# A graph network on one core: five steps of an aggregate moved ahead of a raw piece, and norms that scale and split half by half

### What is the reference?

```python
def layernorm(x): return (x - mean(x)) / sqrt(var(x) + 1e-5)
def net0(h): m = adj @ h;  return tanh(concat([h, m]) @ W1 + b1) @ W2 + b2
def net1(h): return adj @ (h @ weight) + bias
def net2(h):
    h = h @ W_embed
    for i in range(3): h = relu(adj @ (h @ Wl[i] + bl[i]))
    return (h @ W_proj + b_proj) * nodemask
def net3(h):
    for W, b in ((W0, b0), (W1, b1), (W2, b2)): h = relu(adj @ (h @ W + b))
    return (h @ Wout + bout) * nodemask
for net in (net0, net1, net2, net3): x = layernorm(x + net(x))
```

### Which lines change?

On TensorE the first five steps of the aggregate (1, 0) of the first pair are issued between step 12 and the rest of the aggregate (0, 1), ahead of its last raw piece; `stage` then starts that aggregate at step 5. On VectorE `scale` splits each half right behind scaling it, where before both halves were scaled and then both split; this holds for every norm with a split behind it, in all four pairs.

```diff
+EARLY_STEPS = 5
-            def scale(k, s, u):
+            def scale(k, s, u, rounded=False):
...
                     dve.wait_ge(ln_rstd[s], n_node(k, h, u))
                     nc.vector.tensor_tensor(half_of(spare if k == 7 else xn[s], h), y(s, h), per_node(ln_d[s], h),
                                             ALU.mult).then_inc(ln_scaled[s], 1)
+                    if rounded:
+                        split_stat(s, u, k + 1, features_of(xn[s], k + 1, h), h)
 
             def norm(k, s, u):
 
                 shift(k, s, u)
-                scale(k, s, u)
-                if k < 7 and (k + 1, s) not in ON_RAW:
-                    for h in range(2):
-                        split_stat(s, u, k + 1, features_of(xn[s], k + 1, h), h)
+                scale(k, s, u, k < 7 and (k + 1, s) not in ON_RAW)
...
                 first, second = DENSE_AT[k0, s0]
-                aggregate(k, s, u, 0, first)
+                aggregate(k, s, u, EARLY_STEPS if (k, s) == (1, 0) and begins(u) else 0, first)
                 first_dense(k0, s0, u0)
...
-            aggregate(0, 1, 0, 4, None)
+            aggregate(0, 1, 0, 4, 12)
+            aggregate(1, 0, 0, 0, EARLY_STEPS)
+            aggregate(0, 1, 0, 12, None)
             pe.wait_ge(ones_set, 4)
```

### What did one profiled run look like?

How to read it: one execution, slowest core, us unless ns; L and a number is a source line. 1 busy time by engine, 2 the same in 40 slices (tenths; PEclk the granted TensorE clock), 3 DMA queues, 4 the chain that set the end, 5 groups by cost and what they waited for, 6 DMA issues and landing times.

```text
span 715.1 us, 9973 instructions
## 1 busy us (share of the span) xinstructions
PE 703.2 (98%) x4230; PEld 533.8 (75%) x4230; DVE 305.2 (43%) x532; ACT 274.5 (38%) x451; POOL 115.7 (16%) x113
## 2 busy tenths in 40 slices
PE   7899999999999999999999999999999999999997
PEld 3368888887656888888665788888855588888886
DVE  6584214314657313232665622242275652133214
ACT  5554213514554312432545432253255452124212
POOL 0262001000346000100126400100023520010000
PEclk9999999999999999999999999999999999999999
DMA  9624000000605200000340700000043000000000
GB/s 348 247 106 175 1 0 1 1 1 14 252 16 198 83 0 1 1 1 0 118 149 16 280 1 1 1 0 1 1 139 140 4 1 0 1 1 1 1 0 31
DMA packets 10252, 41.70 MB, mean 58 GB/s; under 512 B 2272, under 2 KB 3040, under 8 KB 6112
## 3 DMA queue, kind: packets, MB, share of 16 engines
q1 hardware_dynamic: 10208, 41.06, 15.8%
HBM read 38.96 MB, written 2.10 MB: 57 GB/s over the span
## 4 chain that ended last, share of the span: by engine, by line
PE 95%; DMA 3%; DVE 1%; ACT 1%; SPq 0%; issue 0%; DVEq 0%
PE agg L1010 69%; PE agg L969 6%; PE den L879 4%; PE agg L879 4%; PE agg L982 4%; DMA raw<-adj_t 3%; PE den L866 3%; PE den L853 2%; PE agg L1027 1%; PE den L892 1%; PE agg L904 1%; PE den L904 0%; DVE a_lo L643 0%; ACT a_hi L463 0%; SPq L300 0%
## 5 line engine op out<-in xcount | busy, mean ns | idle before, releaser
L1010 PE MATMUL agg<-a_hi,stat 128*128 128x512 f32 x1056 | 335.0, 393 | 0.0
L1010 PEld LDWEIGHTS agg<-a_hi,stat 128*128 128x128 f32 x1056 | 195.8, 188 | 47.2 <-issue 8.1
L1010 PE MATMUL agg<-a_lo,stat 128*128 128x512 f32 x560 | 219.0, 391 | 0.0
L1010 PEld LDWEIGHTS agg<-a_lo,stat 128*128 128x128 f32 x560 | 105.1, 188 | 25.2 <-issue 3.2
L498 ACT ACTIVATE work<-agg 128x512 f32<-128x512 f32 x70 | 41.8, 597 | 178.0 <-PE agg L1010 177.9
L1010 PE MATMUL agg<-a_hi,xstat 128*128 128x512 f32 x256 | 101.2, 396 | 0.0
L1010 PE MATMUL agg<-a_lo,xstat 128*128 128x512 f32 x256 | 100.6, 393 | 0.0
L643 DVE TENSOR_TENSOR a_lo<-raw,a_hi 128x2048 fp32r<-128x2048 f32 x32 | 73.0, 2288 | 24.5 <-ACT a_hi L463 24.3
L666 DVE TENSOR_TENSOR work<-den,const 128x512 f32<-128x512 f32 x32 | 22.2, 692 | 142.2 <-PE den L879 142.2
L418 POOL TENSOR_TENSOR xn<-xn,spare 128x512 f32<-128x512 f32 x16 | 36.0, 2249 | 274.3 <-DVE xstat L649 274.3
L570 ACT ACTIVATE stat<-work 128x512 fp32r<-128x512 f32 x64 | 40.5, 633 | 88.2 <-DVE work L666 88.2
(11 more groups left out here) (84 smaller groups left out, 608.9 us busy)
## 6 DMA issues: line engine op xcount, KB each, us to landing
raw<-adj_t SPq DMA_DIRECT2D x32, 1024.0 KB, 6.5
x_in<-x SPq DMA_DIRECT2D x8, 256.0 KB, 5.7
node_in<-x_feat SPq DMA_DIRECT2D x16, 128.0 KB, 5.9
out<-spare SPq DMA_DIRECT2D x7, 256.0 KB, 2.1
const<-consts SPq DMA_DIRECT2D x1, 704.0 KB, 5.6
spare<-weights SPq DMA_DIRECT2D x1, 192.0 KB, 2.8
const<-consts SPq DMA_DIRECT2D x1, 129.0 KB, 11.6
work<-weights SPq DMA_DIRECT2D x1, 128.0 KB, 3.3
```

The lines of the kernel that those rows point to most:

```text
L1010: ins = nc.tensor.matmul(agg[s][:, cols(h)], stationary[:, c, at], src[s][:, c, cols(h)], start=(c == 0 and i == 0), stop=(c == CH - 1 and ...
```

### What were the times without the change?

| | |
|---|---|
| time, median of 3 runs | 716.66 us (716.02 to 716.88) |
| the profiled execution: time, span | 716.89 us, 715.1 us |
| TensorE matmul busy | 703.2 us (98%) |
| TensorE weight load busy | 533.8 us (75%) |
| VectorE busy | 305.2 us (43%) |
| ScalarE busy | 274.5 us (38%) |
| GpSimd busy | 115.7 us (16%) |
| chain that ended last | PE 95%, DMA 3%, DVE 1%, ACT 1% |
| the core's mean granted clock | 0.998 |

### What did the forecast say?

The prediction took TensorE, busy 98% of the span, to bound the kernel; 0.3 + 0.9 + 0.3 + 0.4, less the small gain, was given as about 1.6 us, hence 718.2 us, range 716.8 to 719.6.

### Did it help?

The edit cost 0.64% of the run time.

| | before | after |
|---|---|---|
| time, median of 6 runs each | 716.86 us | 721.49 us |
| range of the runs | 716.02 to 717.51 us | 721.26 to 721.65 us |
| the profiled execution's span | 715.1 us | 719.8 us |
| TensorE matmul busy | 703.2 us | 705.0 us |
| chain that ended last: PE, DVE, ACT, DMA | 95, 1, 1, 3% | 89, 4, 3, 2% |

The ratio is 1.0064, 95% interval 1.0054 to 1.0074: the change costs 4.6 us. In this trace every line of the kernel's functions stands one further down on VectorE, ScalarE and GpSimd (L738 is now L739, L649 is L650, L484 is L485).

A forecast was written before the change was run, and what follows sets the result against it.

The forecast's parts named there:

- the lift of network 2: First pair: feature split slips about 1.65 us, TensorE stalls about 0.9 us; three later pairs: 0.1 us each.
- the start: Five moved steps (1.35 us) ahead of the first round's last raw piece: gain 0 to 0.1 us, against 0.3 us added.
- the length of the norm: Each half runs scale, 0.50 us hand-over and rounding, split: 2.50 us instead of 1.63, VectorE 0.87 us later behind each norm.
- the restart: Restarting TensorE after the four stalls, one in each pair, may add 0.1 us each, 0.4 us in the sum.
- only one delay of 0.87: Three later pairs: a single norm's VectorE delay counts against TensorE's slack of 0.97 and 0.78 us, costing 0.1 us each.
- the addition: GpSimd's addition at the start may stretch the first half's split; pre-layer then about 0.5 us later, half counted, 0.3 us.
- The terms 0.3, 0.9, 0.3 and 0.4: GpSimd's addition at the start, the first pair's stall, the three later pairs' stalls, and TensorE's restarts; summed to about 1.6 us.

### Why was the prediction right in direction and wrong in size?

The forecast was 718.2 us, slower (with a chance of one half for slower by over 0.2%), at most 719.6; the kernel took 721.49 us against 716.86.

**The cause.** Nearly all of the loss comes from the norms' new order: with the new order alone the kernel took 721.02 us against 716.52 (ratio 1.0061), with the moved steps alone 717.47 (1.0020), and with the new order undone behind the networks 1 and 2, and all else as changed, 717.10 (1.0006). VectorE takes its instructions in the order of the program. When both halves were scaled first, the second scaling ran while ScalarE rounded the first half. With scale and split of one half together, VectorE idles 0.48 us for each rounding, and ScalarE in turn idles 0.82 us for the second scaling; both come out of a norm 0.9 us later. TensorE feels it at the lifts, the dense layers that open the networks 2 and 3 and need both engines. Of the 4.64 us by which it was late in the end, it lost 1.16 us and 3 x 0.17 us at the lift of network 2 in the first slot, 3 x 0.7 us at that of network 3 in the first slot, and 0.59 us at the start, which the moved steps cost.

**Right: the length of the norm.** The prediction had VectorE 0.87 us later behind each norm, from the hand-over of 0.50 us that now stands in both halves; 0.90 us were measured (2.53 us instead of 1.63).

**Nearly right: the lift of network 2.** The prediction had VectorE's feature split 1.65 us late in the first pair, behind two norms, and a stall of 0.9 us, with 0.1 us for the restart; it came 2.42 us late by its start, 0.6 us of which are the start's own delay, and the stall cost 1.16 us. In each later pair it had a stall of 0.1 us and 0.1 us of restart; 0.17 to 0.18 us were measured.

**Wrong: the places in the sum ended at that lift.** In the three later pairs the prediction counted "only one delay of 0.87", against the slack of network 2's lift: only the norms behind network 1 were followed to a place where TensorE waits. The delay behind the norm of network 2 was put at nothing, and it cost 2.1 us, the largest part of the miss. That norm, of the second slot, stands on VectorE and ScalarE just ahead of the work for the first slot's lift of network 3. There VectorE has no adjacency split in its way, and before it was idle for 1.58 us ahead of its feature split; but what it waits for is ScalarE. ScalarE has to round the second half, then load the tanh table (1.28 us), then copy and move the features, without idle time up to TensorE's lift. In the first pair the load starts at 126.42 instead of 123.73 us and the first move at 128.92 instead of 126.39. TensorE was 1.78 us late just ahead of that lift, so beside it ScalarE was 0.91 us late at the load and 0.75 us at the move, the two feature copies having taken 1.07 us instead of 1.23. TensorE starts 0.15 us behind the end of the first move, which takes 0.62 us. Before, that would have been at about 127.16, and TensorE came at 127.33, a slack of 0.17 us. 0.75 less 0.17 is 0.58 us, and 0.58 us were lost at the first matmul, and 0.12 us more behind it. The last pair, which has no tanh left to load a table for, lost nothing there. With the table load moved behind the lift, and everything else as changed, the three stalls vanished and the kernel took 718.81 us (1.0038), although VectorE's splits were just as late. The Trainium skill (ScalarE: Activation LUTs, What ACT_TABLE_LOAD costs) has 1283 ns for the load and 1380 ns for a drain with it. The load agrees with the trace's 1.28 us. Of a drain nothing is seen here: the feature copies begin 1.4 us after the last rounding, and the measurement decides.

**Wrong in a small way: the addition.** The terms 0.3, 0.9, 0.3 and 0.4 make 1.9 us, less a gain of at most 0.1 us 1.8, and not the 1.6 us of the prediction. The same places measured 0.59, 1.16 and 0.52 us, together 2.27.

**The start: the mechanism right, half of its size.** The prediction expected no gain from the moved steps, as the small dense layer behind the last raw piece (the pre-layer) waits for ScalarE's copies of that piece and for a feature load. It gave half a chance to GpSimd's addition holding up the split that the steps need, with 0.5 us for it; so it counted 0.3. The addition did: the split is on record from 25.32 and the addition from 25.34, the addition took its usual 1.09 us, and the split 1.39 us instead of 0.42. The raw piece moved by 0.8 us and TensorE left the start 0.59 us late. With the addition held back the split took 0.42 us and the kernel 716.89 us against 716.82 before (1.0001, interval 0.9992 to 1.0010). That is no gain either, and 1.35 us of steps put ahead of the raw piece would have been worth 715.2 us if the gap had been the limit. They came out of the place where they covered ScalarE's copies: TensorE then waits 0.83 us ahead of the pre-layer. Nor could the pre-layer have been done much sooner: the second half of its feature load, issued at 27.9 us before and landing 2.9 us later, came at about 30.7, and the pre-layer started at 30.82. Whether the 0.6 us are all due to the meeting with GpSimd is not settled, since the intervals of the kernels with and without the hold overlap. The Trainium skill (SBUF — State Buffer, SBUF: two separate sides) says that a VectorE operation with two SBUF inputs and a GpSimd operation that reads SBUF exclude each other: the one that starts first keeps the shared ports for its whole instruction. The trace agrees in the size of it, with 1.39 us where the split alone takes 0.42 and the addition 1.09; the two starts, 0.02 us apart, don't tell which was first.

What stays open: 0.27 us spread over the run in steps of 0.04 us or less. Such steps also separate traces of kernels that don't differ there, by up to 0.5 us at the end.

### What carries over to other kernels?

When one engine hands each half to another and takes it back, let it do the first part of both halves before the second part of either: the partner's time is then covered by the other half. Done half by half, the engine sits idle for the partner twice, here 0.9 us a norm, and everything behind it comes that much later. Before pricing such a delay, follow it on both engines of the hand-over to every later place where the bottleneck engine waits on them, and read each place's slack, since the delay costs only what exceeds it; a table load or a large split between the hand-over and that place takes the slack away. Work moved into one gap of a busy engine comes out of another place: look what it was covering there.

### What did the runs show of the hardware?

Short delays of TensorE are not all told as idle time. At the second pair's lift (2, 0) the four matmuls of before start 0.23 us apart and those of after 0.29, 0.26 and 0.33 us apart. TensorE's timeline of the kernel after:

```profile
233.88 0.46 PE L853 MATMUL den<-feat_hi,w_hi 128*128 128x512 f32 x1
234.17 0.39 PE L853 MATMUL den<-feat_mix,w_mix 128*128 128x512 f32 x1
234.43 0.50 PE L853 MATMUL den<-feat_hi,w_hi 128*128 128x512 f32 x1
234.76 0.40 PE L853 MATMUL den<-feat_mix,w_mix 128*128 128x512 f32 x1
```

No idle time stands beside them, as each still overlaps the one before, and yet TensorE is 0.17 us later behind them. With the old order of the norms behind the networks 1 and 2 these delays are gone, so they are waits for the features that the profile doesn't tell. In all, 2.1 us of waits at the lifts stand against about 3.8 us of delay; only the comparison of equal instructions' starts shows the difference.
